# A linear-attention block and a soft mixture of experts in one launch: LayerNorm 3 and the keys by halves, the experts' inner values in a ring of five banks

## The edit

1. **Stage 1, order.** All four lists of calls are written in another order. On PE `project(0)` stands ahead of `turn_xn(1)`; on ACT the weights are copied ahead of `xnT(0)`; on POOL `other_masks` and `slot_rows` stand right behind `apply1(0)`; `slots_residual` goes up, ahead of the last slots and of all queries.
2. **Banks.** The queries use banks 3 and 6 throughout. The slots are kept by halves: groups 0 and 1 in bank 0, groups 2 and 3 in bank 1. The experts' eight half groups take banks 2, 4, 5, 6, 3 in a ring; bank 7 is for all turns.
3. **LayerNorm 3** by halves from the statistics on, POOL's part too.
4. **Experts.** Semaphores by half group. The products of groups 0 to 2 move from DVE to POOL; the one of group 3 stays on DVE. The factor 0.25 moves into ACT's copy. PE's list interleaves the groups in another way. POOL's second eight additions of the output bias stand behind its products.
5. **Keys by halves.** Copy, turn, shift, key and value products and the keys' scaling are done for slots 0 to 7 and 8 to 15 apart; the values' shift goes to ACT.

The diff, cut to its core:

```diff
-BANK_Q = tuple(b % 2 if b < QUERIES1 else 6 + b % 2 for b in range(NB))
+BANK_Q = tuple((3, 6)[b % 2] for b in range(NB))
+BANK_UP = tuple((2, 4, 5, 6, 3)[i % 5] for i in range(2 * G))
+BANK_TURN = 7
...
-            rstd1(0); apply1(0); rstd1(1); apply1(1); rstd1(3); rstd1(5); apply1(2); apply1(3); add_bias(0)
+            rstd1(0); apply1(0); other_masks(); slot_rows(); rstd1(1); rstd1(3); apply1(1); apply1(2); apply1(3)
...
+            for half in range(2):
+                groups = slice(2 * half, 2 * half + 2)
+                pool.wait_ge(mv3_ok, half + 1)
+                pool.tensor_tensor(ve3[:, groups], mv3[:, groups, 1], epsT[:, groups], ALU.add).then_inc(ve3_ok, 1)
+                pool.wait_ge(ve3_ok, half + 1)
+                pool.tensor_tensor(rs3[:, groups], ve3[:, groups], mhalf[:, groups], ALU.pow).then_inc(rs3_ok, 1)
+            for g in range(G - 1):
+                pool.wait_ge(sg_ok, 2 * g + 2)
+                if g >= 2:
+                    pool.wait_ge(ta_ok, g - 1)
+                pool.tensor_tensor(act[:, g % 2], sg[g % 2][:, 0, :], sg[g % 2][:, 1, :], ALU.mult).then_inc(act_ok, 1)
             out_bias(8, NB)
...
-            keep_xnT(0); keep_weights(); keep_feature_weights(); keep_xnT(1); squares(0); keep_xnT(2); features(0)
+            keep_weights(); keep_feature_weights(); keep_xnT(0); squares(0); keep_xnT(1); features(0); squares(1)
...
+            tanh(0, 0); tanh(0, 1); tanh(1, 0); tanh(1, 1); tanh(2, 0); tanh(2, 1)
+            act_columns(0); tanh(3, 0); act_columns(1); tanh(3, 1); act_columns(2); act_columns(3)
+            sc.wait_ge(kvp_ok, 4)
+            sc.activation(vT[:, :, :].rearrange("p s b -> p (s b)"), ps[:, 5, 0:2 * P], ACT.Identity,
+                          bias=vecT[:, BCV:BCV + 1]).then_inc(vT_ok, 1)
...
+            slot_stats(0); slot_stats(1); slot_apply(0); slot_apply(1); slot_gains(0); slot_gains(1)
+            silu(0, 0); silu(0, 1); silu(1, 0); silu(1, 1); silu(2, 0); silu(2, 1); silu(3, 0); silu(3, 1)
+            last_products(); keep_slots2(0); keep_o2T(0); keep_slots2(1); keep_keys(0); keep_o2T(1); keep_keys(1)
...
-                wait(pe, ex_ok, NB)
+                if bank == 3:
+                    wait(pe, xn2T_ok, NB)
+                else:
+                    wait(pe, x2_ok, NB)
...
+            turn_qz(15); slots(12); turn_xn2(14); attention_out(15); slot_values(13); turn_pr(13); scores(14)
+            slots_residual(); slot_values(14); turn_xn2(15); slot_sums(2); turn_pr(14); scores(15); slots(13)
...
+            hidden_bias(0, 0); hidden_bias(0, 1); hidden_bias(1, 0)
+            turn_xh(0)
+            wait(pe, q2_ok, NB)
+            pe.wait_ge(e_in, 16 * (8 + S))
+            hidden_bias(1, 1); hidden_bias(2, 0)
+            experts_in(0, 0); turn_xh(1); experts_in(0, 1); experts_in(1, 0); experts_in(1, 1); experts_in(2, 0)
+            hidden_bias(2, 1); experts_in(2, 1); turn_act(0); hidden_bias(3, 0); experts_in(3, 0); turn_act(1)
+            hidden_bias(3, 1); experts_in(3, 1); experts_out(0); turn_act(2); experts_out(1); turn_act(3)
+            experts_out(2); turn_slots(0); experts_out(3); slot_keys_values(0); turn_slots(1); slot_keys_values(1)
```

More of the change, by code:

```diff
@@ L421, in _ @@
[L421 to L425, removed]
@@ L835, in _ @@
-            ve.wait_ge(hT_zero, 1)
-            for half in range(2):
-                for g in (2 * half, 2 * half + 1):
-                    last = ve.tensor_scalar(xh[:, g, :], ps[:, 0, g * P:(g + 1) * P], mv3[:, g, 0:1],
+            stats1(0); moments1(0); center_weights(); set_biases(); stats1(1); stats1(2); moments1(1); stats1(3)
+            moments1(2); moments1(3); stats1(4); moments1(4); stats1(5); moments1(5); stats1(6); norms_sq(0)
+            exponents(0); moments1(6); center_slot_weights(); sums(0); norms(0); norms_sq(1); mask_kv(0)
@@ L1137, in turn_act, with hidden_bias, turn_xh @@
-            def turn_act(g):
-                pe.wait_ge(act_ok, g + 1)
-                if g >= 1:
-                    pe.wait_ge(actT_ok, g)
+            def hidden_bias(g, u):
+                i = 2 * g + u
+                wait(pe, sg_ok, i - 4)
+                pe.matmul(ps[:, BANK_UP[i], :], rep3[:, g, :], parts[:, 0, u * F:(u + 1) * F],
+                          start=True, stop=False, skip_group_check=True)
+            def turn_xh(half):
+                pe.wait_ge(xh_ok, half + 1)
+                wait(pe, hg_ok, half)
+                for g in range(2):
+                    last = pe.transpose(ps[:, BANK_TURN, g * P:(g + 1) * P], xh[:, 2 * half + g, :], ident[:, :])
+                last.then_inc(xhT_ok, 1)
@@ new lines, in experts_in @@
+            def experts_in(g, u):
+                pe.wait_ge(hT_ok, 1 + g // 2)
+                w = (W1s, Wgs)[u]
+                for j in range(EG):
+                    last = pe.matmul(ps[j * Q:(j + 1) * Q, BANK_UP[2 * g + u], :], hT[:, g * EG + j, :],
+                                     w[:, g * EG + j, :], start=False, stop=True, skip_group_check=True)
+                last.then_inc(up_ok, 1)
+            def turn_act(g):
+                if g < G - 1:
+                    pe.wait_ge(act_ok, g + 1)
+                else:
+                    pe.wait_ge(act3_ok, 1)
+                wait(pe, actT_ok, g)
@@ L1151, in experts_out, with turn_slots, slot_keys_values @@
                 last.then_inc(y_ok, 1)
+            def turn_slots(half):
+                pe.wait_ge(o2s_ok, half + 1)
+                for g in range(2):
+                    last = pe.transpose(ps[:, 2, (2 * half + g) * P:(2 * half + g + 1) * P], o2[:, 2 * half + g, :],
+                                        ident[:, :])
+                last.then_inc(to_ok, 1)
+            def slot_keys_values(half):
+                pe.wait_ge(o2_ok, half + 1)
+                cols = slice(half * P, (half + 1) * P)
+                pe.matmul(ps[:, 4, cols], W[:, CK, :], o2T[:, cols], start=True, stop=True).then_inc(kvp_ok, 1)
+                pe.matmul(ps[:, 5, cols], W[:, CV, :], o2T[:, cols], start=True, stop=True).then_inc(kvp_ok, 1)
```

330 lines of the change are left out of this document (146 added, 184 removed).

## The program it belongs to

```python
x = x + attn(layernorm(x))        # linear attention, 16 heads of 8, features exp(proj - 0.5*sq_norm)
x = x + ffn(layernorm(x))

def ffn(x):                       # 16 slots, 16 experts, one slot each
    o = q + mha(q, x, x, d_...)               # the slots gather from the 256 rows
    h = layernorm(o) * e_ln_g + e_ln_b        # LayerNorm 3
    u = silu(einsum(h, e_W1) + e_b1)          # 128 -> 512 for each expert
    g = silu(einsum(h, e_Wg) + e_bg)
    o = o + einsum(u * g, e_W2) + e_b2        # 512 -> 128
    return mha(x, o, o, c_...)                # the rows gather from the slots
```

## Baseline

| | |
|---|---|
| median of 3 runs | 202.02 us |
| profiled execution, its own time | 202.6 us |
| span of that execution | 201.0 us |
| PE busy | 177.6 us, 88% |
| PEld busy | 136.7 us, 68% |
| DVE busy | 141.8 us, 71% |
| ACT busy | 116.4 us, 58% |
| POOL busy | 143.2 us, 71% |
| granted TensorE clock | 0.999 |

### Profiler output for the unedited kernel

How to read it: one execution, slowest core, us unless ns; L and a number is a source line. 1 busy time by engine, 2 the same in 40 slices (tenths; PEclk the granted TensorE clock), 3 DMA queues, 4 the chain that set the end, 5 groups by cost and what they waited for, 6 DMA issues and landing times.

```text
span 201.0 us, 4687 instructions
## 1 busy us (share of the span) xinstructions
PE 177.6 (88%) x1435; PEld 136.7 (68%) x1435; DVE 141.8 (71%) x410; ACT 116.4 (58%) x296; POOL 143.2 (71%) x284
## 2 busy tenths in 40 slices
PE   0556889999999999999999999979856899999993
PEld 0423567778777787777878866625544689999993
DVE  1455768888778868569886552568426999999962
ACT  1302456787778987688877684435411465665561
POOL 4295687889889994699678590580007999999960
PEclk9999999999999999999999999999999999999999
DMA  3759926999990000000000000000000001111122
GB/s 91 236 156 373 335 62 192 369 351 335 364 298 9 0 2 3 2 2 3 0 0 3 5 2 0 0 3 3 0 0 0 0 29 52 52 57 43 39 82 78
DMA packets 19658, 18.24 MB, mean 91 GB/s; under 512 B 1273, under 2 KB 15442, under 8 KB 19634
## 3 DMA queue, kind: packets, MB, share of 16 engines
q1 hardware_dynamic: 18130, 16.76, 26.4%
q10 hardware_dynamic: 1504, 1.18, 1.8%
HBM read 15.84 MB, written 2.10 MB: 89 GB/s over the span
## 4 chain that ended last, share of the span: by engine, by line
PE 61%; DVE 18%; issue 8%; DMA 5%; POOL 4%; ACT 1%; ACTq 1%; DVEq 0%; POOLq 0%
PE ps L976 14%; PE ps L1046 6%; DVE mx L900 5%; DVE sm L886 5%; PE ps L1088 4%; PE ps L986 4%; PE ps L1134 4%; PE ps L1079 4%; PE ps L1029 3%; PE ps L1009 3%; DMA X<-in_L_attn_x_dram 3%; PE ps L999 3%; DMA out_dram<-V2s 2%; PE ps L1019 2%; DVE V2s L896 2%
## 5 line engine op out<-in xcount | busy, mean ns | idle before, releaser
L976 PE MATMUL ps<-Wproj,xnT 128*128 128x512 f32 x64 | 32.1, 626 | 2.2 <-DVE ex L760 2.2
L458 POOL TENSOR_TENSOR xnT<-xn,head 128x256 f32<-128x256 f32 x16 | 12.0, 752 | 17.8 <-DVE xn L870 16.5
L451 POOL TENSOR_TENSOR pr<-ft,rsm 128x256 f32<-128x256 f32 x32 | 19.2, 622 | 0.9 <-DVE rsm L891 0.9
L617 ACT ACTIVATE ft<-ex 128x512 f32<-128x512 f32 x16 | 10.1, 631 | 16.7 <-DVE ex L881 9.6
L976 PEld LDWEIGHTS ps<-Wproj,xnT 128*128 128x128 f32 x64 | 11.5, 200 | 11.0 <-issue 10.8
L737 DVE TENSOR_REDUCE ss<-sq 128x64 f32<-128x512 f32 x16 | 10.9, 682 | 10.7 <-ACT sq L523 10.5
L1193 PE MATMUL ps<-xnT,XN2T 128*128 128x256 f32 x64 | 16.5, 383 | 1.8 <-POOL xnT L458 1.0
L1220 PE MATMUL ps<-sq,prT 128*128 128x128 f32 x128 | 16.8, 275 | 0.0
L1046 PE MATMUL ps<-XN2T,Ad 128*128 128x256 f32 x64 | 16.7, 384 | 0.0
L407 POOL TENSOR_SCALAR xn<-X,nm,rs 128x127 f32<-128x127 f32 x32 | 15.2, 483 | 1.3
L516 ACT ACTIVATE pr<-ps,nmax 128x256 f32<-128x256 f32 x32 | 14.8, 471 | 2.0 <-DVE nmax L776 1.7
(11 more groups left out here) (172 smaller groups left out, 506.8 us busy)
## 6 DMA issues: line engine op xcount, KB each, us to landing
W1s<-in_L_ffn_e_W_dram SPq DMA_DIRECT2D x4, 1024.0 KB, 8.2
Wgs<-in_L_ffn_e_Wg_dram SPq DMA_DIRECT2D x4, 1024.0 KB, 8.6
W2s<-in_L_ffn_e_W_dram SPq DMA_DIRECT2D x16, 256.0 KB, 8.4
out_dram<-V2s SPq DMA_DIRECT2D x16, 128.0 KB, 1.7
X<-in_L_attn_x_dram SPq DMA_DIRECT2D x2, 512.0 KB, 6.6
X<-in_L_attn_x_dram ACTq DMA_DIRECT2D x1, 512.0 KB, 7.1
X<-in_L_attn_x_dram ACTq DMA_DIRECT2D x1, 384.0 KB, 6.0
X<-in_L_attn_x_dram ACTq DMA_DIRECT2D x1, 128.0 KB, 2.5
```

Of the source, the lines that this page charges most:

```text
L451: last = pool.tensor_tensor(heads(at[:, k, j * HS:(j + 1) * HS], S), heads(ep[:, k, j * HS:(j + 1) * HS], S), over(rsm[:, k, j * H:(j + 1) ...
L458: pool.tensor_tensor(heads(BDk[:, k, :], S), under(kT[:, :, b], H), over(head8[:, :], S), ALU.mult).then_inc(bdk_ok, 1)
L976: last = pe.matmul(ps[:, j, :], xnT[:, k, j * P:(j + 1) * P], Wproj[:, :], start=True, stop=True)
```

## A guess before measuring

PE was taken as full in the first stage behind a chained start, and waiting in the experts. Terms -2.2 - 0.3 - 0.5 - 0.95 + 0.3 - 1.05 = -4.7 took 202.0 to 197.3 us; range 195.0 to 200.3.

## Timing with the edit

| | before | after |
|---|---|---|
| median | 202.04 us (4 runs, 202.0 to 202.53) | 196.24 us (4 runs, 196.03 to 196.71) |
| profiled execution: span | 201.0 us | 195.2 us |
| PE, POOL busy | 177.6, 143.2 us | 179.0, 147.7 us |

The account below looks back on a forecast made before the run.

Parts of the forecast that it names:

- Start: First blocks: project(0) ahead of block 1's transposes on PE begins near 10.6 instead of 12.79 us; -2.2 us.
- rival (a): Start's gain eaten before the steady stretch by late weights, xn(1) or PE waits in blocks 1 to 4; 199.5 us, chance 0.14.
- Order of blocks 1 to 15: First stage's steady blocks: same PE instructions in new order, bounds -2.6 to +2.6 us; taken as 0.
- slower rival: Steady blocks: an instruction stands ahead of its operand, PE waits once in each of eleven blocks; 0.5 each gives 202.8 us, chance 0.08.
- End of stage 1: Slots' residual moved up between the last blocks' scores; only its 0.34 us wait is won, -0.3 us.
- LayerNorm 3: Before the first expert product: one bias product less ahead of the turn and a faster first shift addition; -0.5 us.
- Experts: PE's queue 15.0 us against 15.95, POOL's products hidden, -0.95; last product on DVE beside POOL's additions, +0.3 us.
- Keys: From last expert copy to masked keys: first half runs under the last second product, 3.22 to 2.17 us; -1.05.
- Added wait: POOL's products and eight additions end 14.4 us after the first expert product, keys at about 17.2; covered by 2.8 us.
- Third stage: Second attention to the end: same code, so the same 49.8 us after the first masked keys.

Follow-up runs that it names:

- trace of the additions: Changed kernel with all sixteen POOL additions of the output bias ahead of LayerNorm 3's roots, instead of eight behind the experts' products: 197.45 us, ratio 0.9744.
- second traces of the two kernels: Both kernels run again with no edit: the kernel before 202.14 us (ratio 1.0006), the changed kernel 196.2 us (ratio 0.9695).
- third median of the changed kernel: Changed kernel run a third time, on another chip, with no edit: 197.83 us (6 runs, 196.23 to 199.39), ratio 0.9746.
- whole keys: Changed kernel with the slots' keys and values made of all slots at once behind the last expert group, instead of by halves: 198.26 us, ratio 0.9768.

## Afterwards

### Why the prediction was right, point by point

**Start, -2.2 forecast, -3.1 by project(15).** Right in its mechanism: order of project(0) (undone: 4.6 us back), POOL's masks in its idle time, exponents' loop unchanged. Mis-sized was the step that took the weights' copies as fixed "to 10.17". By this kernel's chain project(0) is the landing plus 4.3, and 6.31 + 4.3 is the forecast's 10.6; but the landing was 6.31 only in that one execution. With 5.27 it is 9.60. So the 0.9 above the forecast was not foreseen but fell to it with that landing; with 7.38, in the trace of the additions, project(0) is at 12.29, which is rival (a)'s late weights. The waiting row of a load that nothing waits for tells where it fell once, and the change put it on the path.

**Order of blocks 1 to 15, 0.** Right: +0.06 from project(0) to project(15), made of +0.24 up to project(4) and -0.18 in the eleven blocks behind it. The wait per block of the slower rival did not come.

**End of stage 1, -0.3.** Measured -0.31.

**LayerNorm 3, -0.5.** Measured -0.69: 2.50 to 1.81 from the first bias to the first product. Both causes are there: three biases instead of four stand ahead of the turn, and the shift takes 0.29 without POOL beside it. The forecast took 0.51 for that and so 0.31 instead of 0.53 off, but the row of 0.51 at 132.24 lies beside POOL's additions too (129.09 to 134.73). Held back to whole, the roots and normalizations cost 0.09.

**Experts, -0.95 + 0.3 forecast, -0.34 measured.** PE is the bound and POOL's products are hidden, as said; the sum of PE's queue was too short. From start to start in the trace it is 7.46 for the half groups (those that a transpose follows take 1.00, the one that a bias follows 0.97, the others 0.86 to 0.89), 0.94 for the biases, 2.16 for the turns, 4.31 for the second products and 0.74 for two pairs of transposes, 15.61, where I had 7.3, 0.8, 2.3, 4.0 and 0.6. One of the pairs is LayerNorm 3's own second half, which before stood in the piece ahead of the experts. The last product's neighbour cost 0.17, not 0.3. By the Trainium skill (SBUF — State Buffer, "Who interferes with whom") the two kinds of instruction contend for an exclusive lock, and the order of issue decides which of them waits. These runs agree as far as they go: 1.04 against 0.69 and 0.63 against 0.29 are 0.35 and 0.34 more, below one addition's 0.75 (6.02 / 8).

**Keys, -1.05.** Measured -0.95 in the piece; net of the transposes that it puts into the experts -0.43.

**Added wait, covered by 2.8.** Right: POOL, with products and additions done, still waits 2.77 us ahead of the first masked keys.

**Third stage, 0.** Measured -0.38, which was a late store in the one execution of before that was profiled; by its second trace nothing (49.43 against 49.39).

From 4.7 to 5.8: 1.0 more at the start, 0.2 at LayerNorm 3 and 0.4 in the third stage; 0.3 less in the experts, 0.1 at the keys, 0.1 in the blocks. The largest of these hangs on when the weights land. The second traces of the two kernels (spans 200.5 and 194.7) give the same 5.8 from other parts: project(15) 3.48 earlier, with the weights at 4.79, then 0.32, 0.68, 0.35 and 0.96 as in the table, and 0.04 in the third stage. With the third median of the changed kernel the gain is 4.3, below the forecast. So the mechanism was right piece by piece, and on which side of 4.7 the total falls is decided by what varies from execution to execution.

### What to carry over

When a wait is taken off a path, look at what is next in line there, and whether it is a thing that varies: a transfer whose landing was hidden may now set the start, and one trace gives only one sample of it. Splitting a serial chain into halves pays less than the chain's own rows say, because the first half's work moves into the stage before, where PE was already the bound (here 0.43 of 0.95 us was left). An operand wait on PE is not its price; compare the spacing of the instructions on either side.

### What the runs showed of the chip

The landing of the attention weights scatters from execution to execution with issues at the same times: first operation on them at 4.79, 4.96, 4.96, 5.12, 5.16, 5.17, 5.24, 5.27, 5.60, 6.31, 7.38 and 7.67 us in the traces where the loads are issued alike, with old and new lists. The packets narrow it down: the last of the 256 packets of 512 bytes in ACT's queue, the rows of Wv and Wo, ended at 5.69, 6.77 and 7.17 us in the three late traces (6.31, 7.38, 7.67) and between 4.44 and 5.16 in the nine others, 0.35 to 0.63 ahead of the first operation each time. So it is ACT's two loads, one or both, that are late; what holds them up stays open. Nor is it settled why x rows issued 0.5 us earlier, behind one weight instead of two in ACT's queue, were there over 2 us earlier.

Project(1) took 1.96 us in most traces, but 3.33, 3.55 and 3.50 in three, as slow as project(0) is in all fourteen (3.26 to 3.75), while the column of the granted clock reads 1.00; so it is not this column that shows it. From project(0) to project(4) that cost 22.67 - 20.65 = 2.0 us, in the trace with whole keys:

```profile
16.24 3.33 PE L1003 MATMUL ps<-Wproj,xnT 128*128 128x512 f32 x4
```

And in four of the fourteen traces TensorE's granted clock falls at the start of the third stage. The stretches of 2 us there, of the changed kernel's first trace and of its third (stretch, us, busy time of PE, PEld, DVE, ACT, POOL, granted clock, DMA):

```profile
146.00:148.00 2.00, 1.40 (x7) 1.25 (x8) 0.17 (x1) 0.07 (x1) 1.44 (x3) 1.00 0.00 0
148.00:150.00 2.00, 1.19 (x6) 0.77 (x5) 1.93 (x4) 0.63 (x1) 1.88 (x3) 1.00 0.00 0
```

```profile
146.00:148.00 2.00, 1.38 (x4) 1.12 (x5) 0.00 (x0) 0.10 (x1) 1.26 (x2) 0.72 0.00 0
148.00:150.00 2.00, 2.00 (x6) 1.20 (x4) 1.38 (x2) 0.00 (x0) 0.74 (x1) 0.50 0.00 0
150.00:152.00 2.00, 1.55 (x7) 0.97 (x7) 1.74 (x4) 0.95 (x2) 1.73 (x3) 0.93 0.00 0
```

The third trace goes to 0.50, that is 1.2 GHz, for some 3 us, and its third stage takes 50.47 us instead of 49.39. Ahead of it PE had done nearly the same in both (from 143 to 146 us busy 2.18 and 2.20 of 3). These three events cost up to 2.5 us (project(15) at 99.42 with the weights at 7.38, against 96.90 with 5.27), 2.0 and 1.1 us in the traced executions, enough for the spread of the medians above; that they make it up in the executions without a trace is not shown.
